# The residual and the norm after the first expert layer move from the second attention into the expert stage

**Profiler page.** One profiled execution on the slowest core, in us unless ns is written; L12 is line 12 of the kernel. 1 busy time (PEld: TensorE's weight loads), 2 busy tenths in 40 slices (PEclk: granted clock), 3 DMA queues, 4 the chain that ended last, 5 costly groups with the idle time before them and its releaser, 6 DMA issues. The chain is left out here.

```text
span 1005.9 us, 27054 instructions
## 1 busy us (share of the span) xinstructions
PE 804.1 (80%) x8254; PEld 614.3 (61%) x8254; DVE 620.1 (62%) x2813; ACT 539.8 (54%) x1365; POOL 456.6 (45%) x549
## 2 busy tenths in 40 slices
PE   5898889999961999999248888888871599999960
PEld 2565555655651788888226555555551499999960
DVE  3787878888871121122035888888854478888870
ACT  2676666776661243343136777777741366666630
POOL 3456455555553154554400223322333347777775
PEclk8999999999985899999758999999975699999995
DMA  3745234342411343342054422212000677777620
GB/s 88 249 170 138 73 70 89 66 92 60 88 42 37 105 133 111 117 127 90 18 172 154 144 62 65 63 35 60 22 22 22 191 215 215 198 216 207 192 59 1
DMA packets 117806, 107.48 MB, mean 107 GB/s; under 512 B 20949, under 2 KB 93152, under 8 KB 117707
## 3 DMA queue, kind: packets, MB, share of 16 engines
q1 hardware_dynamic: 102363, 76.43, 28.8%
q0 software_dynamic: 12768, 28.00, 7.8%
q10 hardware_dynamic: 2576, 1.87, 0.6%
HBM read 69.75 MB, written 42.75 MB: 112 GB/s over the span
## 5 line engine op out<-in xcount | busy, mean ns | idle before, releaser
L822 POOL DMA_INDIRECT scratch_paired<-c_x,c_place x64 | 62.9, 983 | 205.7 <-DVE c_x L1175 191.1
L533 POOL TENSOR_TENSOR a_prob<-a_prob,a_rinv 128x512 f32<-128x512 f32 x64 | 66.9, 1045 | 124.7 <-DVE a_rinv L497 122.7
L623 POOL DMA_INDIRECT scratch_moe<-b_ys,b_token x80 | 77.7, 971 | 100.5 <-DVE b_ys L695 77.5
L670 ACT ACTIVATE b_hT<-b_ps_h 128x320 f32<-128x320 f32 x128 | 55.9, 437 | 98.7 <-PE b_ps_h L648 87.8
L1292 PE MATMUL d_ps_h<-d_xsT,d_w 128*128 128x128 f32 x728 | 99.9, 281 | 0.0
L1267 POOL DMA_INDIRECT out<-d_y,d_dest x91 | 91.0, 1000 | 16.9 <-POOL d_y L1254 12.1
L1302 PE MATMUL d_ps_y<-d_w_mine,d_hT 128*128 128x128 f32 x728 | 96.7, 276 | 0.0
L1292 PEld LDWEIGHTS d_ps_h<-d_xsT,d_w 128*128 128x128 f32 x728 | 90.0, 195 | 2.5 <-DVE d_xsT L1408 1.5
L1324 ACT ACTIVATE d_hT<-d_ps_h 128x512 f32<-128x512 f32 x91 | 54.3, 597 | 65.8 <-PE d_ps_h L1292 65.8
L1302 PEld LDWEIGHTS d_ps_y<-d_w_mine,d_hT 128*128 128x128 f32 x728 | 89.3, 193 | 0.0
L658 PE MATMUL b_ps_y<-b_w,b_hT 128*128 128x128 f32 x640 | 75.6, 277 | 0.7 <-issue 0.6
(11 more groups left out here) (229 smaller groups left out, 1970.4 us busy)
## 6 DMA issues: line engine op xcount, KB each, us to landing
d_w<-scratch_w_pairs SPq DMA_DIRECT2D x91, 256.0 KB
b_w<-in_w SPq DMA_DIRECT2D x32, 256.0 KB
d_xs<-scratch_paired SPq DMA_DIRECT2D x91, 65.5 KB
scratch_slots<-a_zeros POOLq DMA_DIRECT2D x8, 645.0 KB, 4.4
b_xs<-scratch_slots SPq DMA_DIRECT2D x16, 322.5 KB
a_xT<-in_xT SPq DMA_DIRECT2D x16, 256.0 KB
a_kexp<-a_kT SPq DMA_DIRECT2D x128, 32.0 KB
scratch_moe<-a_zeros POOLq DMA_DIRECT2D x8, 512.0 KB, 4.0
```

The source lines that it names most:

```text
L533: nc.gpsimd.tensor_tensor(e, e, rinv[t][:, :].rearrange("p (h a) -> p h a", a=1) .to_broadcast([P, H0, WIN]), ALU.mult).then_inc(sem["a_no ...
L623: pool.indirect_dma_start(dram["moe"], bass.IndirectOffsetOnAxis(token[par][:, t:t + 1], 0), ys[par][:, t, :], None, bounds_check=NT * P - ...
L670: nc.scalar.activation(hT[par][:, k, HALF * half:HALF * half + HALF], p_h[u % 4][:, 0:HALF], ACT.Gelu_apprx_tanh).then_inc(sem["b_gelu"], 1)
L822: pool.indirect_dma_start(dram["paired"], bass.IndirectOffsetOnAxis(place[q][:, u:u + 1], 0), x3[q][:, u, :], None).then_inc(sem[f"c_scatt ...
```

**Timings so far.**

- median of 3 runs: 1009.97 us (1008.92 to 1012.53)
- profiled execution, its own time: 1007.52 us
- span of its profile: 1005.9 us
- busy, share of the span: TensorE 80%, VectorE 62%, ScalarE 54%, GpSimd 45%
- granted TensorE clock, mean: 0.907 of full speed
- DMA: 107.48 MB, 117806 packets

**Task.**

```python
x = _layernorm(x + _L0_attn_ref(x, ...))   # 8 heads, each row sees 31 neighbours
x = _layernorm(x + _L0_ffn_ref(x, ...))    # 16 experts, the best one per row, at most 640 rows each
x = _layernorm(x + _L1_attn_ref(x, ...))   # one head of 64, causal
x = _layernorm(x + _L1_ffn_ref(x, ...))    # 8 experts, the best two per row

def _layernorm(x, axis=-1, eps=1e-05):
    m = jnp.mean(x, axis=axis, keepdims=True)
    v = jnp.var(x, axis=axis, keepdims=True)
    return (x - m) / jnp.sqrt(v + eps)
```

**Modification.** The first attention now puts the gate weight (one over the sum of exponentials) behind each row in `slots`, and stores one number per row in `weight_of`: 1 - EPS for a row that an expert takes, and the variance of its finished row for one that no expert takes. Zeroing of `moe` and the store of `slot_of` are gone. The expert stage adds the residual, normalises, and scatters finished rows over `x1`. The second attention loads `x1` alone, and GpSimd multiplies each row by 1/sqrt(stored number + EPS), worked out once for all rows at the start. In the last stage the norm moves from GpSimd to ScalarE, 14 tiles behind its SiLU. The loops of the second and third stage (`turns`, `rows_of`) are written out in full instead of a loop of the hardware.

```diff
@@ first attention, VectorE, once a batch
-                nc.vector.reciprocal(gprob, total).then_inc(sem["a_gprob"], 1)
...
-                nc.vector.tensor_tensor(gweight[q][:, :], gprob, valid, ALU.mult)
+                nc.vector.reciprocal(y[q][:, :, C + 1], total)
+                dve.wait_ge(sem["a_var_less"], bb + 1)
+                nc.vector.scalar_tensor_tensor(over[:, :], rank, float(CAP), var_less[q][:, :], ALU.is_ge, ALU.mult)\
+                    .then_inc(sem["a_over"], 1)
+                dve.wait_ge(sem["a_over"], bb + 1)
+                nc.vector.tensor_scalar(x1_var[q][:, :], over[:, :], -1.0, 1.0 - EPS, ALU.mult, ALU.add)
...
+                nc.vector.tensor_tensor(half, var, rstd, ALU.mult).then_inc(sem["a_var_std"], 1)
+                dve.wait_ge(sem["a_var_std"], bb + 1)
+                nc.vector.tensor_tensor(square, half, rstd, ALU.mult).then_inc(sem["a_var_one"], 1)
+                dve.wait_ge(sem["a_var_one"], bb + 1)
+                nc.vector.tensor_scalar(var_less[q][:, :], square, -1.0, 1.0 - EPS, ALU.mult, ALU.add)\
+                    .then_inc(sem["a_var_less"], 1)
@@ expert stage: all turns written out; loads, GpSimd, TensorE
+        for e in range(E0):
+            body(e // 2, e % 2, e == 0, e == E0 - 1)
...
                 wait(sp, sem["b_token"], e)
+                wait(sp, sem["b_res"], NCAP * e)
                 load(e + 1, 1 - par)
...
             for t in range(NCAP):
-                pool.indirect_dma_start(dram["moe"], bass.IndirectOffsetOnAxis(token[par][:, t:t + 1], 0),
-                                        ys[par][:, t, :], None, bounds_check=NT * P - 1, oob_is_err=False)\
+                wait_apart(pool, sem["b_x2"], NCAP * e + t + 1)
+                pool.indirect_dma_start(dram["x1"], bass.IndirectOffsetOnAxis(token[par][:, t:t + 1], 0),
+                                        x2[par][:, t, :], None, bounds_check=NT * P - 1, oob_is_err=False)\
...
-            wait(pe, sem["b_ys_sb"], 2 * e)
+            wait(pe, sem["b_res"], NCAP * e)
@@ expert stage, ScalarE: after the eight GELUs of expert e
+        def normalise(e, par, rounds):
+            act.wait_ge(sem["b_shift"], e + 1)
+            wait(act, sem[f"b_x2_out{par}"], 16 * NCAP * rounds)
+            for t in range(NCAP):
+                nc.scalar.activation(x2[par][:, t, :], res[par][:, t, :], ACT.Identity, bias=shift[par][:, t:t + 1],
+                                     scale=rstd[par][:, t:t + 1]).then_inc(sem["b_x2"], 1)
...
+            if not first:
+                normalise(e - 1, 1 - par, it - 1 + par)
+            if last:
+                normalise(e, par, it)
@@ expert stage, VectorE: after the second product of expert e
-            nc.vector.tensor_copy(ys[par][:, 0:4, :].rearrange("p t c -> p (t c)"), p_y[0][:, :]).then_inc(sem["b_ys_sb"], 1)
-            nc.vector.tensor_copy(ys[par][:, 4, :], p_y[1][:, 0:C]).then_inc(sem["b_ys_sb"], 1)
+            for t in range(NCAP):
+                nc.vector.scalar_tensor_tensor(res[par][:, t, :], p_y[t // 4][:, P * (t % 4):P * (t % 4) + P],
+                                               xs[par][:, t, C + 1:C + 2], xs[par][:, t, 0:C], ALU.mult, ALU.add)\
+                    .then_inc(sem["b_res"], 1)
+            for t in range(NCAP):
+                wait_apart(dve, sem["b_res"], NCAP * e + t + 1)
+                nc.vector.bn_stats(st[:, t, :], res[par][:, t, :]).then_inc(sem["b_bn"], 1)
+            for t in range(NCAP):
+                wait_apart(dve, sem["b_bn"], NCAP * e + t + 1)
+                nc.vector.bn_aggr(mv[:, t, :], st[:, t, :]).then_inc(sem["b_mv"], 1)
...
+            then(nc.vector.tensor_scalar(var[:, :], mv[:, :, 1], EPS, None, ALU.add))
+            then(nc.vector.tensor_scalar(half_bits[:, :], var[:, :].bitcast(U32), 1, None, ALU.logical_shift_right))
+            then(nc.vector.tensor_scalar(r.bitcast(U32), half_bits[:, :], -1.0, float(0x5f3759df), ALU.mult, ALU.add))
+            for _ in range(3):
+                then(nc.vector.scalar_tensor_tensor(square[:, :], r, -0.5, r, ALU.mult, ALU.mult))
+                then(nc.vector.tensor_tensor(part[:, :], square[:, :], var[:, :], ALU.mult))
+                then(nc.vector.scalar_tensor_tensor(r, part[:, :], 1.5, r, ALU.add, ALU.mult))
+            nc.vector.scalar_tensor_tensor(shift[par][:, :], mv[:, :, 0], -1.0, r, ALU.mult, ALU.mult)\
+                .then_inc(sem["b_shift"], 1)
@@ second attention: all steps written out; loads, GpSimd
+        for n in range(-UNROLL, NT + 13):
+            body(n // UNROLL, n % UNROLL)
...
-            sp.dma_start(weight[par][:, :], dram["weight_of"][b]).then_inc(sem[f"c_x1_in{par}"], 16)
             sp.dma_start(x1[par][:, :, :], x1_rows[b]).then_inc(sem[f"c_x1_in{par}"], 16)
-            sp.dma_start(moe[par][:, :, :], moe_rows[b]).then_inc(sem[f"c_x1_in{par}"], 16)
+        sp.dma_start(x1_var[:, :, :], dram["weight_of"].rearrange("b p t -> p b t")).then_inc(sem["c_x1_var_in"], 16)
...
+            if t == 1 and lagged(it, s, -3):
+                q = 1 - par
...
+                wait(pool, sem["c_x2T_ps"], b)
+                wait(pool, sem["c_res2"], TPS * b)
+                scale = rescale[3][:, b + 1, :]
+                nc.gpsimd.tensor_tensor(x2[q][:, :, :], x1[q][:, :, :],
+                                        scale.rearrange("p (t a) -> p t a", a=1).to_broadcast([P, TPS, C]), ALU.mult)\
+                    .then_inc(sem["c_x2"], 1)
@@ second attention: ScalarE's norm and VectorE's residual go (so do bn_stats, bn_aggr and five Newton steps)
-                for u in range(TPS):
-                    nc.scalar.activation(x2[1 - par][:, u, :], res1[:, u, :], ACT.Identity, bias=ln[0][:, 5, u:u + 1],
-                                         scale=ln[0][:, 4, u:u + 1]).then_inc(sem["c_x2"], 1)
...
-                for u in range(TPS):
-                    nc.vector.scalar_tensor_tensor(res1[:, u, :], moe[q][:, u, :], weight[q][:, u:u + 1], x1[q][:, u, :],
-                                                   ALU.mult, ALU.add).then_inc(sem["c_res1"], 1)
@@ last stage: from GpSimd to ScalarE
-            nc.gpsimd.tensor_scalar(y[q][:, :], res[q][:, :], scalars[:, 1, j:j + 1], scalars[:, 4, j:j + 1],
-                                    ALU.mult, ALU.add).then_inc(sem["d_y_sb"], 1)
...
+            nc.scalar.activation(y[q][:, :], res[q][:, :], ACT.Identity, bias=scalars[:, 4, j:j + 1], scale=scalars[:, 1, j:j + 1])\
+                .then_inc(sem["d_y_sb"], 1)
...
+            if n >= NORM_LAG:
+                normalise(n - NORM_LAG)
+        for m in range(N - NORM_LAG, N):
+            normalise(m)
```

More of the change, by code:

```diff
@@ L33 @@
 NCAP = CAP // P
-ROW0 = C + 1
+ROW0 = C + 2
 DQ = 64
@@ L146, in phase_attention0 @@
     batch_n = sb("batch_n", [P, E0])
-    g = sb("g", [P, 6, TPS])
-    gweight = [sb(f"gweight{i}", [P, TPS]) for i in range(2)]
+    g = sb("g", [P, 5, TPS])
+    var_less = [sb(f"var_less{i}", [P, TPS]) for i in range(2)]
+    over, x1_var = sb("over", [P, TPS]), [sb(f"x1_var{i}", [P, TPS]) for i in range(2)]
     slot = [sb(f"slot{i}", [P, TPS], U32) for i in range(2)]
@@ L201, in body @@
                 sp.wait_ge(sem["a_slot"], bb + 1)
-                sp.dma_start(dram["slot_of"][bb], slot[q][:, :]).then_inc(sem[f"a_meta_out{q}"], 16)
-                sp.dma_start(dram["weight_of"][bb], gweight[q][:, :]).then_inc(sem[f"a_meta_out{q}"], 16)
+                sp.dma_start(dram["weight_of"][bb], x1_var[q][:, :]).then_inc(sem[f"a_meta_out{q}"], 16)
         steps(sp, body, 3, 15)
@@ L206, in _ @@
             sp.wait_ge(sem[f"a_y_out{q}"], 16 * NSEQ // 2)
-            sp.wait_ge(sem[f"a_meta_out{q}"], 32 * NSEQ // 2)
+            sp.wait_ge(sem[f"a_meta_out{q}"], 16 * NSEQ // 2)
     @block.tensor
@@ L453, in body @@
                 bb, q = b - 3, 1 - par
-                valid, rank, off, inside, total, gprob = (g[:, i, :] for i in range(6))
+                valid, rank, off, inside, total = (g[:, i, :] for i in range(5))
                 dve.wait_ge(sem["a_rank_ps"], bb + 1)
@@ L465, in body @@
                 nc.vector.tensor_tensor(seen[:, :], seen[:, :], batch_n[:, :], ALU.add)
-                dve.wait_ge(sem["a_total"], bb + 1)
-                nc.vector.reciprocal(gprob, total).then_inc(sem["a_gprob"], 1)
                 dve.wait_ge(sem["a_rank"], bb + 1)
@@ L476, in body @@
                     dve.wait_ge(sem[f"a_scatter_out{q}"], 64 * (it - 1 if q == 0 else it - 2))
-                    dve.wait_ge(sem[f"a_meta_out{q}"], 32 * (it - 1 if q == 0 else it - 2))
+                    dve.wait_ge(sem[f"a_meta_out{q}"], 16 * (it - 1 if q == 0 else it - 2))
                     nc.vector.tensor_scalar(y[q][:, :, C], y[q][:, :, C], float(2 * SEQ), None, ALU.add)
-                dve.wait_ge(sem["a_gprob"], bb + 1)
-                nc.vector.tensor_tensor(gweight[q][:, :], gprob, valid, ALU.mult)
+                dve.wait_ge(sem["a_total"], bb + 1)
+                nc.vector.reciprocal(y[q][:, :, C + 1], total)
```

(87 more changed lines are left out.)

**After the run.** New time over old: 1.0063, so slower.

The changed kernel takes 1015.92 us (median of 8 runs, 1012.84 to 1020.88) against 1008.61 us for the kernel before (8 runs beside them, 1005.26 to 1012.53): 1.0063 of before, interval 1.0039 to 1.0088. Its profiled execution took 1013.15 us, with a span of 1011.5 us and a mean granted clock of 0.911; it is one of the shortest of the eight, and the longest, of 1020.88 us, had a clock of 0.901. The forecast was 1001 us.

The account below looks back on a forecast made before the run. Each stage has its own limit: TensorE paces the experts, VectorE and the hand-overs around it the second attention. -22 - 2 + 12 + 5 + 4 - 6 = -9 us gave 1001 us, 8 times in 10 between 984 and 1017.

Parts of the forecast that it names:

- 22 us of gain: Second attention: work taken off VectorE and ScalarE, with one multiplication a batch given to GpSimd, makes it 22 us shorter.
- two thirds of TensorE's idle time as the gain: Second attention: TensorE idle 4 of 25 us, so at most 33 of some 215 us can go; two thirds taken, -22 us.
- own way to a slower kernel: Second attention held by its hand-overs, its 22 us missing while experts stall: about 1023 us; slower by over 0.5% had 0.20.
- TensorE stall 0.8 us an expert: Expert stage: row load waits some 1.5 us for the residual, slack is some 0.8 us; TensorE stalls, +12 us.
- a longer end: End of the expert stage: the last expert's normalisation lengthens it by about 5 us.
- a shorter start: Second attention: its shorter start saves 2 us.
- VectorE's added small operations: First attention: the small operations added on VectorE cost +4 us.
- ScalarE's norm fits: Last stage: ScalarE's added 0.41 to 0.48 us a tile just fits TensorE's period of 1.9 us.
- The end behind TensorE: Kernel's end: 0.46 us of normalising leaves each of GpSimd's last scatters of 1.0 us, -6 us.

**Why the prediction was wrong.**

**The main cause.** The prediction gave the second attention 22 us of gain; it became 9.2 us longer. The change puts one multiplication of 128x512 values a batch on GpSimd. It takes 1.04 us and starts right where VectorE comes to the gate's +1, which is held until GpSimd is done: 0.79 us and not 0.15. The +1 stands ahead of the row maximum of the third tile, for which ScalarE's exponential and then TensorE wait. A batch goes to 14.60 us where it takes 13.96 without the stall and took 14.23 before, and TensorE's longer gap is followed in every second batch by a fall of its granted clock from 2.4 to 1.2 GHz, another 1.6 us each, six times. With the multiplication moved to ScalarE and all else as changed, the kernel took 999.58 us, 0.9873 of before, against 1.0063 with it; the stretch from the first batch to the last went from 224.4 to 210.5 us. With the multiplication left on GpSimd but run while VectorE waits for scores, the kernel took 1001.27 us (the kernel before took 1028.38 beside it) and the stretch 211.2. And the kernel before with one spare multiplication of the same size, released at the same place, became 1.0077 of itself. The prediction named the multiplication in half a sentence and gave it no price.

**The step that failed: two thirds of TensorE's idle time as the gain.** The prediction read VectorE at 21.73 of 25 us as what paces the stage, and took TensorE's idle 33 us (4 of 25 us of some 215 are 34) as the bound of the gain, and two thirds of it as the gain. VectorE's busy share was high because the norm's work filled time in which it would have waited. With some 50 us of that work gone, VectorE waits instead for the scores of the first tile of a batch, 47.8 us in all against 21.9 before (groups by line and form; before, then after):

```profile
L1047 DVE TENSOR_REDUCE c_nmx<-c_ps_s 128x1 f32<-128x128 f32 x16 | 4.7, 291 | 21.9 <-PE c_ps_s L862 21.9
```
```profile
L1095 DVE TENSOR_REDUCE c_nmx<-c_ps_s 128x1 f32<-128x128 f32 x16 | 4.7, 292 | 47.8 <-PE c_ps_s L909 47.8
```

Read from the waits, what sets the pace is a chain through three engines: scores, the gate's small operations with the row maximum behind them, exponential, projections' copies, scores of the next batch. Most of the removed work was not in it. With the multiplication on ScalarE, out of VectorE's way, a batch takes 13.96 us and not 14.23, some 0.3 us for about 3 us of VectorE work removed, and the whole stretch is 4.7 us shorter, not 22. The prediction's own way to a slower kernel, a stage held by its chain of hand-overs (about 1023 us), is what happened, and beyond it the stage got slower, for which no term stood in the sum.

**The expert stage: right in kind, too high in size.** The prediction had the load of the next expert's rows wait for the residual and TensorE stall 0.8 us an expert, 12 us. The load is issued 1.5 us after the second product's end, as forecast; TensorE waits about 0.5 us for it, and the stage is 7.0 us longer. With a third buffer for the rows the stage went from 164.66 to 157.26 us, and the kernel to 0.9995 of before: the late load is all of that cost. From the stage's last TensorE work to the first of the second attention, where +5 us were forecast for a longer end and -2 for a shorter start, it is +1.1; inside the second attention's 9.2 us the first two batches got 5.6 us shorter.

**The first attention: wrong in sign, cause open.** +4 us were forecast for VectorE's added small operations; the stage got 5.5 us shorter. The kernel before writes zeros to DRAM for the experts' results there, the changed kernel doesn't, and the prediction left this removal out of its sum. Between 75 and 90 us, before and then after (us; TensorE, its weight loading, VectorE, ScalarE, GpSimd busy; clock, DMA share, GB/s):

```profile
75.00:90.00 15.00, 12.04 (x206) 7.79 (x199) 12.10 (x42) 8.36 (x22) 8.59 (x10) 0.89 0.65 178
```
```profile
75.00:90.00 15.00, 14.36 (x265) 8.77 (x258) 13.13 (x51) 11.23 (x29) 8.23 (x8) 1.00 0.33 84
```

The batch begun at 73 us took 20.0 us before and 16.6 after, from one copy of the queries to the next. But the kernel before has two more falls of the clock in this stage, at about 140 and 242 us, when these writes are long over, and the changed kernel has none up to 285 us. In the two profiles with the writes TensorE starts on the experts at 328.0 and 335.7 us, in the five without at 322.5 to 325.1. The writes' removal alone wasn't tried, so they are a likely part of the cause and no more. Nor are the added operations shown to cost nothing: late batches of the stage took 16.5 to 17.1 us before (a longer one with a fall left out) and 17.0 to 17.6 after.

**The last stage: right.** ScalarE's norm fits: TensorE is busy 50.00 of 50 us with it, at 42.2 us of ScalarE (from 850 to 900 us). The end behind TensorE is 4.5 us shorter (6 forecast), since the last scatters no longer alternate with 0.46 us of normalising.

The measured 1015.92 us lies between 984 and 1017 us, the stated range, but by luck: the second attention came out 31 us worse than forecast, and the first attention (9.5 us) and the expert stage (5 us), both better than forecast, took back half of it. The sum hung on one gain of 22 us that rested on a busy share.

**What to carry to other kernels.**

A high busy share is no proof that an engine paces a stage: look at what the chain's next step waits for, and whether the work to be removed stands in that chain or in a wait. An operation given to GpSimd "for free" can have its price on VectorE, as the +1 here paid 0.64 us a batch: find out which VectorE operation it will run beside, and either move it to ScalarE or, with one more buffer, to a time in which VectorE waits. When a tile gets a second reader, its reload moves: compare the load's time to landing with the slack that was left.

**What was not expected of the hardware.**

- A VectorE operation on 32 values a partition took 0.15 us alone and 0.79 us beside a GpSimd multiplication of 128x512; written with two SBUF inputs instead of a constant it was held just as long (0.80 us), while an aggregation with one input took its usual 0.18 us beside the same GpSimd operation.
- A stall of 0.64 us was followed by far more: TensorE busy 0.92 of 2.40 us, then a clock at half rate, 1.6 us more for that batch, and with batches of 14.6 and 16.2 us this repeated in every second batch, six times. With the wait of 0.8 us gone from that gap, one such fall was left with the scaling on ScalarE and three with the earlier multiplication, so gaps of the shorter length don't rule falls out. That the gap brings the falls fits all these traces but is not shown: no run changed the gap by other means than the GpSimd operation, and none shows why it is every second batch.
